# A vision-transformer layer on one core: new orders in the front and the expert loop, a one-hot routing with the picks innermost, row numbers in one plane of 16-bit floats

## The chip, the core and the metric

The kernel runs on one core of a Trainium2 chip. The core has five engines with a queue each: PE (TensorE, matrix products), DVE (VectorE), ACT (ScalarE), POOL (GpSimd) and SP (SyncE, which here only issues DMAs). Each queue runs its instructions in program order; engines wait for each other through semaphores. The metric is the device time of one execution in microseconds (us), the median of several runs.

## The reference

One layer on 8 images of 64 x 64 x 3: patches at three scales along a Hilbert curve become 256 tokens and a class token per image (2056 rows of 192); then a state-space convolution, and a mixture of 8 experts of which each row uses 2.

```python
h = tok(x, W0..W2, Wf, idx0..idx2)            # (8, 256, 192): gathers, three projections, interpolation
h = concat([cls_tok, h])                      # (8, 257, 192)
K = einsum('dn,dnl->dl', CB, exp(dA * l)).real
h = h + irfft(rfft(layernorm(h)) * rfft(K))   # a causal convolution per channel
x = layernorm(h)
top_p, top_i = top_k(softmax(x @ w_gate), 2)  # two experts of 8 for each row
h = h + sum over the two of top_p * (gelu(x @ w_fc[e]) @ w_proj[e])      # 192 -> 768 -> 192
```

## The kernel before, in words

**Front** (0 to 89 us). POOL gathers the pixels: `raw2` (2 gathers), `raw1` (8), `raw0` (two halves of 16, semaphores `raw0a_in` and `raw0b_in`, L581). PE turns and projects them (level 2, level 1, level 0); ACT copies results out of PSUM. Beside that ACT and DVE build the tables of the convolution (`xtab`: 32 exponentials `xenvelopes` at L659, sines at L665, products `part_done` at L932), and PE makes the kernel's transform `khat`. `by_image(half)` (L701, ACT) regroups half of `raw0` as soon as its gathers have landed; from there `turn_level0`, `fused` and the normalization of that half follow.

**Convolution** (89 to 134 us). For four pairs of images: a forward transform, products with `khat` on DVE, an inverse transform, all with 128x384 matmuls in 32-bit floats.

**Logits and routing** (to 171 us). Per pair, the normalized rows are turned on PE and multiplied with the gate (`turn_x`, `logit_strips`, `logits_back`); the 8 rows of the last position come on their own. The routing on DVE picks two experts for each row, ranks the picks (PE, L1531 and L1535) and finds for each of 40 blocks of 128 slots which row stands in which slot. For that, every one of 34 picks per partition (17 tiles, two picks) becomes a one-hot over the 40 blocks (`ohb`, L1226), the same multiplied with the row number (`mvb`, L1227), and a one-hot over the 128 slots (`ohs`, L1231); 34 matmuls of `ohs` with `mvb` (L1541) give the row of each slot. Row numbers are split in two planes of 8 bits, as 16-bit floats with 8 bits of mantissa. The result is `idx` (L1248).

**Rows through memory.** SP writes the base result to `out` (L547, L548) and the normalized rows, with the gates behind them, to `x_rows` (L553, L554; 1.65 MB). POOL gathers the rows of a block from `x_rows` by `idx` (L612), and adds results to `out` (L621); its first gather waits for `idx_ready` and for the end of the `x_rows` write (`x_out`).

**Expert loop** (176 to 342 us). Per block: `turn_rows`, `up` (10 matmuls, L1559), GELU on ACT (L854), `turn_hidden`, a split of the hidden values in a high and a low half of 16 bits (ACT L857, DVE L1279), `down` (18 matmuls), the gate (L1272), the scatter. The weights are split the same way, in 24 **units** (three for each expert: two of 128x768, one of 128x1152): ACT writes the high half (`high_parts`, L778), DVE the low half (`low_parts`, L1056), counted by the semaphore `piece_low`. Units 0 to 8 are split ahead of the loop, the others in iterations 1 to 7 of it, in the order that the table `UNIT_SLOTS` gives; block 8 waits for all 24.

**Buffers of the units.** An expert's three units are loaded into one of three rooms, `UNIT_ROOM = [0, 0, 1, 0, 2, 1, 0, 2]`. SP loads a unit when the unit before it in the same room has been split. Expert 3 uses room 0 after expert 1, so the load of unit 11 waits for the low half of unit 5:

```python
before = [m for m in range(e) if UNIT_ROOM[m] == UNIT_ROOM[e]]
if before:
    sp.wait_ge(piece_low, 3 * before[-1] + n % 3 + 1)
...
unit_loads_of(3)
sp.wait_ge(h2_ready, B)
sp.wait_ge(h2last_ready, 1)
...
sp.wait_ge(gates_ready, 1)
sp.wait_ge(xlow_ready, B // 2 + 1)
```

The first of the last two pairs stands ahead of the writes to `out`, the second ahead of those to `x_rows`.

Of the kernel before, what the change touches and what calls it, by code (L numbers as in the profile page):

```python
# [26 lines left out]
BF16 = mybir.dt.bfloat16  # L27
# [42 lines left out]
READY_UNITS = 9  # L70
UNIT_SLOTS = {i: (7 + 2 * i, 8 + 2 * i) for i in range(1, 7)} | {7: (21, 22, 23)}
# [19 lines left out]
def shape_constants():  # L91
# [19 lines left out]
    ids = np.stack([(rows + 1) % 256, (rows + 1) // 256], -1) * valid[:, :, None]  # L111
    put("ids", np.concatenate([ids, ids], 1).reshape(P, -1))
# [66 lines left out]
def vit_layer(nc, t, out):  # L179

    with ExitStack() as ctx:
# [52 lines left out]
        pos_i = sb("pos_i", [P, 2, TILES], I32)  # L234
        blk_i = sb("blk_i", [P, 2, TILES], I32)
        slt_i = sb("slt_i", [P, 2, TILES], I32)
        blk_f = sb("blk_f", [P, 2 * TILES], BF16)
        slt_f = sb("slt_f", [P, 2 * TILES], BF16)
# [6 lines left out]
        slotv = sb("slotv", [P, 2 * NBLK])  # L245
        gsel = sb("gsel", [P, 2, NE])
        gate = sb("gate", [P, XS_RING])
        pick_consts = stats[:, :, :].rearrange("p k n -> p (k n)").bitcast(BF16)
        iota16, ids16 = pick_consts[:, 0:P], pick_consts[:, P:P + 4 * TILES]
# [80 lines left out]
        ohs = ohs_f.bitcast(BF16).rearrange("p (k s) -> p k s", s=P)  # L330
        ohb_f, at = view(sroom, at, [P, TILES * NBLK])
        ohb = ohb_f.bitcast(BF16).rearrange("p (k s) -> p k s", s=NBLK)
        mvb_f, at = view(sroom, at, [P, 2 * TILES * NBLK])
        mvb = mvb_f.bitcast(BF16).rearrange("p (k c s) -> p k c s", c=2, s=NBLK)
# [101 lines left out]
        xt_ps, xt_sb, logit_ps = sem("xt_ps"), sem("xt_sb"), sem("logit_ps")  # L436
        strip_ps, strip_sb, lg_ready = sem("strip_ps"), sem("strip_sb"), sem("lg_ready")
        gate_zero, norm_ready, parts_ps, parts_sb = sem("gate_zero"), sem("norm_ready"), sem("parts_ps"), sem("parts_sb")
        gap_ready, gexp_ready, gates_ready = sem("gap_ready"), sem("gexp_ready"), sem("gates_ready")
# [200 lines left out]
        def _(act):  # L640
# [33 lines left out]
            def level12_patches():  # L674
# [4 lines left out]
                act.wait_ge(t1_ps, 1)  # L679
                nc.scalar.activation(t1.rearrange("p b s -> p (b s)"), pf[0:96, 2048:3072], ACT.Copy).then_inc(t1_sb, 1)  # L680

            def level12():
# [5 lines left out]
                                     ACT.Identity, bias=tb[:, 1:2]).then_inc(y2_sb, 1)  # L688
                act.wait_ge(y1_ps, 1)
# [28 lines left out]
            def khat_inputs():  # L718
# [3 lines left out]
                                     ACT.Copy).then_inc(kt_ready, 1)  # L722
                act.wait_ge(khat_ps, 1)
# [4 lines left out]
            def fused(half):  # L728

                for c in range(4):  # L730
                    act.wait_ge(h_ps, 4 * half + c + 1)
                    ins = nc.scalar.activation(h[:, half, 2 * c:2 * c + 2, :].rearrange("p b d -> p (b d)"),
                                               ps[:, 4 * half + c, 0:2 * D], ACT.Copy)
                    ins.then_inc(h_sb if half else h_copied, 1)
# [101 lines left out]
            x_turned(2)  # L836
            strips(2)
            second_norm(3)
            x_turned(3)
            strips(3)  # L840
            high_parts(6, 7)
            x_high(B // 2)
            act.wait_ge(xt_ps, B // 2 + 1)
            nc.scalar.activation(xt_last[:, 0], ps[:, 6, 0:B], ACT.Copy)
            nc.scalar.activation(xt_last[0:D2, 1], ps[0:D2, 7, 0:B], ACT.Copy).then_inc(xt_sb, 1)
            high_parts(8)

            act.wait_ge(gap_ready, 1)
            nc.scalar.activation(rs[:, 5], rs[:, 4], ACT.Exp).then_inc(gexp_ready, 1)

            def gelu(i, par):
# [3 lines left out]
                                     ACT.Gelu_apprx_tanh, scale=fc_back).then_inc(hs_ready, 1)  # L855
                act.wait_ge(ht_ps, i + 1)
                nc.scalar.activation(hh[:, par].rearrange("p (k n) -> p k n", k=2), ps[:, 2:4, 0:H // 2], ACT.Copy, scale=h_scale).then_inc(hh_ready, 1)  # L857


            for i in range(NBLK):  # L860
                high_parts(*UNIT_SLOTS.get(i, ()))
                gelu(i, i % 2)
# [3 lines left out]
        def _(dve):  # L866
# [110 lines left out]
            dve.wait_ge(zs_ps, 1)  # L977
            v.tensor_copy(z_shared[ROW0:P, :], ps[ROW0:P, 6, 0:D]).then_inc(zs_sb, 1)
# [3 lines left out]
            part_done(3)  # L982
            dve.wait_ge(zs_sb, 1)
# [26 lines left out]
            own.inc(v.tensor_copy(ident16[:, :], ident))  # L1010

# [142 lines left out]
            low_parts(3, 4)  # L1154
# [5 lines left out]
            low_parts(5)  # L1160
# [3 lines left out]
            own.inc(v.tensor_copy(iota16, C["iota_s"]))  # L1164
            own.inc(v.tensor_copy(ids16, C["ids"]))


            own.inc(v.tensor_copy(ltri16[:, :], C["ltri"]))
            own.inc(v.memset(ones16[:, :], 1.0))
            own.inc(v.memset(ohb16[:, TILES], 0.0))  # L1170
            pair_logits(3)
            own.sync()
            dve.wait_ge(logit_ps, B // 2 + 1)
            own.inc(v.tensor_copy(lg[0:B, 2 * B], ps[0:B, 7, 0:NE]))
# [38 lines left out]
            own.link(v.tensor_scalar(cnt[:, 3], cnt[:, 3], float(P), None, ALU.mult))  # L1213
            own.link(v.tensor_tensor(rt[:, 0], rank[:, 0:TILES], bc(cnt[:, 3], 1, TILES), ALU.add))
# [5 lines left out]
            own.link(v.tensor_copy(pos_i[:, :, :], pos[:, :, :]))  # L1220
            own.inc(v.tensor_scalar(blk_i[:, :, :], pos_i[:, :, :], 7, None, ALU.arith_shift_right))
            own.link(v.tensor_scalar(slt_i[:, :, :], pos_i[:, :, :], P - 1, None, ALU.bitwise_and))
            own.inc(v.tensor_copy(blk_f[:, :], blk_i[:, :, :].rearrange("p k j -> p (k j)")))
            own.link(v.tensor_copy(slt_f[:, :], slt_i[:, :, :].rearrange("p k j -> p (k j)")))
# [436 lines left out]
```

## Time and profile before

| | |
|---|---|
| median of 3 runs | 357.76 us (357.52 to 359.44) |
| the profiled execution: time, span | 357.56 us, 355.7 us |
| busy: PE, DVE, POOL, ACT | 272.1, 232.5, 188.2, 171.8 us |
| mean granted clock of PE | 0.89 of full speed |
| moved by DMA | 35.46 MB |

The span runs from the first to the last instruction of the profiled execution; its time has 1.86 us more around that. Busy shares are means over stages with different limits; what a change is worth is read in its stage.

### The profile page before, as it was taken

How to read it: one execution, taken by the hardware profiler on the slowest of the kernel's cores; microseconds unless marked ns; L12 is line 12 of the kernel's file. 1: busy time of each engine (PE TensorE's matmuls, PEld its weight loads, DVE VectorE, ACT ScalarE, POOL GpSimd, SP SyncE). 2: the span in 40 equal slices, each digit the busy share in tenths (PEclk: the TensorE clock that was granted, in tenths of full speed). 3: DMA queues.
4: the chain of work that ended last, by engine and by line, in shares of the span. 5: the costliest groups of instructions: out<-in, count | busy, mean ns of one | idle time of the engine just before them, and what ended most of it. 6: DMA issues, size and time to landing. Idle time of an engine off the chain costs nothing.

```text
span 355.7 us, 7094 instructions
## 1 busy us (share of the span) xinstructions
PE 272.1 (76%) x2334; PEld 205.9 (58%) x2334; DVE 232.5 (65%) x535; ACT 171.8 (48%) x269; POOL 188.2 (53%) x151
## 2 busy tenths in 40 slices
PE   0523983978999997312278988999999999999960
PEld 0412943856555654112156766878887888788840
DVE  4999977245799987699649896445544554455430
ACT  5957676325450387510057784444444444444430
POOL 3888788760201333500607765667665766666431
PEclk9975585999999999555599999999999999999996
DMA  4993190830605223756447512333242333231300
GB/s 127 309 292 134 19 348 12 276 100 2 155 1 157 68 87 90 217 179 191 110 149 200 138 26 36 48 51 50 32 56 45 47 41 53 41 50 18 32 2 0
DMA packets 22815, 35.46 MB, mean 100 GB/s; under 512 B 5350, under 2 KB 16092, under 8 KB 22782
## 3 DMA queue, kind: packets, MB, share of 16 engines
q1 hardware_dynamic: 13406, 26.77, 24.5%
q0 software_dynamic: 9088, 7.65, 14.3%
q10 hardware_dynamic: 288, 0.59, 0.5%
q8 instruction: 22, 0.36, 0.4%
q14 instruction: 11, 0.09, 0.1%
HBM read 29.40 MB, written 7.16 MB: 103 GB/s over the span
## 4 chain that ended last, share of the span: by engine, by line
PE 64%; DVE 17%; ACT 9%; DMA 5%; issue 3%; POOL 0%; POOLq 0%; DVEq 0%; SPq 0%
PE ps L1559 18%; PE ps L1574 10%; PE ps L1582 7%; PE ps L1481 6%; PE ps L1569 5%; PE ps L1440 4%; ACT wroom L659 2%; DMA stage<-w_proj 2%; DVE wroom L1056 2%; PE ps L1333 2%; PE ps L1551 2%; ACT wroom L670 2%; PE ps L1350 2%; PE ps L1318 1%; DVE sroom L1231 1%
## 5 line engine op out<-in xcount | busy, mean ns | idle before, releaser
L621 POOL DMA_INDIRECT out<-sroom,idx x40 | 63.4, 1586 | 55.8 <-DVE sroom L1272 33.9
L1559 PE MATMUL ps<-wroom,sroom 128*128 x400 | 72.9, 330 | 5.8 <-DVE sroom L1257 3.4
L1279 DVE SCALAR_TENSOR_TENSOR sroom<-ps,wsc,sroom 128x768 f16<-128x768 f32 x40 | 40.7, 1018 | 41.6 <-ACT sroom L857 41.6
L612 POOL DMA_INDIRECT sroom<-x_rows,idx x40 | 46.5, 1163 | 34.4 <-DVE idx L1248 22.5
L857 ACT ACTIVATE sroom<-ps,wsc 128x768 f16<-128x768 f32 x40 | 36.0, 900 | 54.5 <-PE ps L1582 54.5
L854 ACT ACTIVATE sroom<-ps,wsc 128x768 f32<-128x768 f32 x40 | 35.9, 898 | 48.8 <-PE ps L1559 48.8
L1559 PEld LDWEIGHTS ps<-wroom,sroom 128*128 128x128 f16 x400 | 38.5, 99 | 29.9 <-issue 9.3
L581 POOL DMA_INDIRECT sroom<-px,id_sb x32 | 43.2, 1349 | 9.8 <-issue 9.8
L1574 PE MATMUL ps<-wroom,sroom 128*128 x480 | 46.5, 247 | 0.2 <-DVE sroom L1279 0.2
L1574 PEld LDWEIGHTS ps<-wroom,sroom 128*128 128x128 f16 x480 | 37.5, 98 | 3.1 <-issue 0.5
L588 POOL TENSOR_TENSOR rstd<-veps,mhalf 128x2 f32<-128x2 f32 (+3 forms) x11 | 9.7, 882 | 51.2 <-DVE veps L972 51.0
L1272 DVE TENSOR_SCALAR sroom<-ps,gate 128x192 f32<-128x192 f32 x40 | 16.7, 418 | 29.8 <-PE ps L1574 28.4
L1582 PE MATMUL ps<-cst,sroom 128*128 128x128 f32 x240 | 33.0, 274 | 1.4 <-ACT sroom L854 1.4
L1582 PEld LDWEIGHTS ps<-cst,sroom 128*128 128x128 f32 x240 | 26.3, 141 | 2.2 <-ACT sroom L854 2.1
L1569 PE MATMUL ps<-wroom,sroom 128*128 x240 | 26.6, 246 | 1.1 <-ACT sroom L857 1.1
L1440 PE MATMUL ps<-uroom,fwd_sb 128*128 128x384 f32 x64 | 21.5, 489 | 0.8 <-DVE sroom L1086 0.8
L1481 PE MATMUL ps<-sroom,inv_sb 128*128 128x384 f32 x64 | 21.5, 488 | 0.0
L1569 PEld LDWEIGHTS ps<-wroom,sroom 128*128 128x128 f16 x240 | 19.5, 98 | 1.6 <-issue 1.3
L1440 PEld LDWEIGHTS ps<-uroom,fwd_sb 128*128 128x128 f32 x64 | 12.0, 190 | 9.7 <-DVE sroom L1086 1.4
L1551 PE MATMUL ps<-ident,sroom 128*128 128x128 f16 x120 | 13.4, 221 | 5.3 <-DMA sroom<-x_rows,idx 5.3
L1257 DVE COPY sroom<-ps 128x384 f16<-128x384 f16 x40 | 13.9, 348 | 4.5 <-PE ps L1551 4.5
L1481 PEld LDWEIGHTS ps<-sroom,inv_sb 128*128 128x128 f32 x64 | 11.9, 190 | 8.1 <-issue 0.7
(272 smaller groups left out, 451.2 us busy)
## 6 DMA issues: line engine op xcount, KB each, us to landing
stage<-w_fc SPq DMA_DIRECT2D x5, 512.0 KB, 5.4
stage<-w_proj SPq DMA_DIRECT2D x5, 512.0 KB, 5.9
stage<-w_proj SPq DMA_DIRECT2D x4, 576.0 KB, 4.9
uroom<-w_fc SPq DMA_DIRECT2D x4, 512.0 KB, 8.5
uroom<-w_proj SPq DMA_DIRECT2D x4, 512.0 KB, 4.4
x_rows<-sroom SPq DMA_DIRECT2D x2, 800.0 KB
sroom<-w_fc SPq DMA_DIRECT2D x4, 384.0 KB, 3.3
sroom<-w_fc SPq DMA_DIRECT2D x8, 192.0 KB, 4.4
```

The costliest lines, as they stand in the source:

```text
L581: nc.gpsimd.indirect_dma_start(raw0[:, half, g * B * 3:(g + 1) * B * 3], None, t["px0"], bass.IndirectOffsetOnAxis(ap=id0[:, half * GP + g ...
L612: nc.gpsimd.indirect_dma_start(xs[:, r, :], None, x_rows, bass.IndirectOffsetOnAxis(ap=idx[:, i:i + 1].bitcast(U32), axis=0), bounds_check ...
L621: nc.gpsimd.indirect_dma_start(out_rows, bass.IndirectOffsetOnAxis(ap=idx[:, i:i + 1].bitcast(U32), axis=0), o_sb[:, i % O_RING, :], None, ...
L854: nc.scalar.activation(hs[:, par].rearrange("p (k n) -> p k n", k=2), ps[:, 0:2, 0:H // 2], ACT.Gelu_apprx_tanh, scale=fc_back).then_inc(h ...
L857: nc.scalar.activation(hh[:, par].rearrange("p (k n) -> p k n", k=2), ps[:, 2:4, 0:H // 2], ACT.Copy, scale=h_scale).then_inc(hh_ready, 1)
L1279: v.scalar_tensor_tensor(out=hl[:, par].rearrange("p (k n) -> p k n", k=2), in0=ps[:, 2:4, 0:H // 2], scalar=h_scale, in1=hh[:, par].rearr ...
L1440: ins = mm(ps[:, 2 * f + k, 0:2 * D], lhsT=fwd[:, m, kt * P:(kt + 1) * P], rhs=u[:, m, 2 * c:2 * c + 2, :], start=m == 0, stop=m == 1)
L1481: ins = mm(ps[:, y_bank(c) + lt, 0:2 * D], lhsT=inv[:, kt, lt * P:(lt + 1) * P], rhs=yhat[:, kt, 2 * c:2 * c + 2, :], start=kt == 0, stop= ...
L1559: ins = mm(ps[:, half, 0:H // 2], lhsT=x3[:, par, x * P:(x + 1) * P], rhs=fc16[:, bass.ds(e * H + (w * N_FC + half * (H // 2)), H // 2)], ...
L1569: mm(ps[:, 5 + par, 0:D], lhsT=hh[:, par, k * P:(k + 1) * P], rhs=pj16[:, bass.ds(e * HT * D + (N_PJ + k * D), D)], start=k == 0, stop=False)
L1574: ins = mm(ps[:, 5 + par, 0:D], lhsT=hidden[:, par, k * P:(k + 1) * P], rhs=pj16[:, bass.ds(e * HT * D + k * D, D)], start=False, stop=k = ...
L1582: ins = nc.tensor.transpose(ps[:, 2 + k // 3, (k % 3) * P:(k % 3 + 1) * P], hs[:, par, k * P:(k + 1) * P], ident)
```

## The change

It has four parts.

- **Order of the front**: on ACT the copy of level 1's patches, and level 1 itself, move past the sines and the exponentials; on PE level 2 goes before level 1's transposes, the convolution kernel's products and `kt` go before `turn_level0(0)`; the second half of `fused` uses the PSUM banks 0 to 3 and waits neither for `khat` nor for the scales; `zs` is copied after the four `part_done`.
- **Order of the logits**: the split of units 3 and 4 on DVE (their low halves) moves behind the last pairs' statistics, that of unit 5 behind the routing; `second_norm(3)` goes before `strips(2)`; the last position's logits go through banks 2 and 3, before the last pair's; four small constants are made earlier.
- **Routing**: the one-hots stand as slots x picks with the 17 picks innermost, so `iota16` holds each number 17 times (ACT writes it, L861 of the change); row numbers are one 16-bit float with 11 bits of mantissa, above 1023 as a negative number; block and slot come from two float steps in place of integer shifts; `idx` from four small instructions; the experts' one-hot `gsel_e` moves behind `idx`.
- **Order of the loop**: units 0 to 10 are split ahead of block 0's end, the others two per iteration, one between GELU and high copy (ACT) or gates and output (DVE) and one behind; `turn_rows(0)` goes behind the reading of block 0's expert number.

```diff
-READY_UNITS = 9
-UNIT_SLOTS = {i: (7 + 2 * i, 8 + 2 * i) for i in range(1, 7)} | {7: (21, 22, 23)}
+READY_UNITS = 11
+def units_beside(i):
+    first = READY_UNITS + 2 * i
+    return [n for n in (first, first + 1) if n < UNITS]
...
-    ids = np.stack([(rows + 1) % 256, (rows + 1) // 256], -1) * valid[:, :, None]
+    ids = np.where(rows < HALF_ROWS, rows + 1, HALF_ROWS - 1 - rows) * valid
...
-            level12_patches()
-            xsines(0)
-            xsines(1)
-            xsines(2)
-            xsines(3)
-            level12()
+            level1_patches()
+            for k in range(4):
+                xsines(k)
+            level2()
             xenvelopes()
+            level1()
+            by_image(0)
             level12_fused()
-            by_image(0)
+            khat_inputs()
             turned(0, 0, B)
             fused(0)
-            khat_inputs()
+            khat_copies()
             by_image(1)
...
             x_turned(2)
+            second_norm(3)
             strips(2)
-            second_norm(3)
             x_turned(3)
...
             mean_times_root(2, n2, norm_ready)
-            low_parts(3, 4)
             n3 = second_stats(3)
             pair_logits(1)
             mean_times_root(3, n3, norm_ready)
             last_positions()
             pair_logits(2)
-            low_parts(5)
+            low_parts(3, 4)
...
-            own.link(v.tensor_tensor(ohb, bc(iota16[:, 0:NBLK], 1, 2 * TILES), bc(blk_f[:, :], 2, NBLK), ALU.is_equal))
-            own.inc(v.tensor_tensor(mvb, bc(ohb, 2, 2), bc(ids16.rearrange("p (k c) -> p k c", c=2), 3, NBLK), ALU.mult))
+            own.link(v.tensor_tensor(ohb, bc(iota16[:, 0:NBLK], 1, 2), bc(blk_k, 2, NBLK), ALU.is_equal))
+            own.inc(v.tensor_tensor(mvb, ohb, bc(ids_k, 2, NBLK), ALU.mult))
             for n in range(2):
-                picks = slice(n * TILES, (n + 1) * TILES)
-                v.tensor_tensor(ohs[:, picks], bc(iota16, 1, TILES), bc(slt_f[:, picks], 2, P),
-                                ALU.is_equal).then_inc(pick_ready, 1)
+                v.tensor_tensor(ohs[:, n], iota16, bc(slt_k[:, n], 1, P), ALU.is_equal).then_inc(pick_ready, 1)
...
-            low_parts(6, 7, 8)
+            low_parts(5, 6, 7)
             turned(0, 0)
             gates(0)
+            low_parts(8, 9, 10)
             turned(1, 1)
             gates(1)
             hidden(0)
+            low_parts(*units_beside(0)[0:1])
             for i in range(1, NBLK):
-                low_parts(*UNIT_SLOTS.get(i, ()))
                 if i + 1 < NBLK:
                     turned(i + 1, (i + 1) % 2)
                     gates(i + 1)
+                low_parts(*units_beside(i - 1)[1:2])
                 output(i - 1)
+                low_parts(*units_beside(i)[0:1])
                 hidden(i)
...
-            turn_rows(0)
             units_of_expert(0)
             e_before = expert(0)
+            turn_rows(0)
             up(0, e_before, 0)
```

**Where the instructions stand.** On DVE before the change, from the third pair's logits to those of the last pair and the first step of the picks (L1056 is `low_parts`, here unit 5):

```order
L1112 COPY lg<-ps 128x2x16 [waits logit_ps]
L1056 SCALAR_TENSOR_TENSOR wroom<-stage,wsc,wroom 128x1152 [waits piece_high]
L1161 MEMSET lg 128x8
L1162 MEMSET sroom 128x1000
...
L1112 COPY lg<-ps 128x2x16 [waits logit_ps]
L1174 COPY lg<-ps 8x8 [waits logit_ps,vec_own]
L1181 TENSOR_REDUCE rs<-lg 128x17 [waits vec_own,lg_ready]
```

Unit 5's low half stands ahead of the whole routing. On DVE with the change, first the same place (L1077 is `low_parts`), then the end of the routing, from the row numbers on:

```order
L1133 COPY lg<-ps 128x2x16 [waits logit_ps]
L1077 SCALAR_TENSOR_TENSOR wroom<-sroom,wsc,wroom 128x768 [waits piece_high] x2
L1181 MEMSET lg 128x8
L1182 MEMSET sroom 128x1000
...
L1261 TENSOR_TENSOR idx<-ps,idx_f 128x40 [waits vec_own]
L1263 TENSOR_TENSOR sroom<-cst,blk_e 128x320
L1264 TENSOR_TENSOR sroom<-sroom,cnt 128x320
L1265 TENSOR_REDUCE late<-sroom 128x40 [waits vec_own]
L1266 TENSOR_SCALAR blk_si<-late 128x40 [waits vec_own]
L1077 SCALAR_TENSOR_TENSOR wroom<-stage,wsc,wroom 128x1152 [waits piece_high]
L1077 SCALAR_TENSOR_TENSOR wroom<-uroom,wsc,wroom 128x768 [waits piece_high] x2
```

Units 3 and 4 stand where unit 5 stood, and unit 5 (the 128x1152 one in `stage`) behind `blk_si`. On SP, with the change, the loads of expert 3 (units 9, 10, 11) and what is issued behind them; the same rows stand there before it, with other line numbers:

```order
L538 DMA sroom<-w_fc 128x768 [waits piece_low]
L541 DMA sroom<-w_fc 64x768 [waits piece_low]
L541 DMA sroom<-w_fc 64x768
L543 DMA stage<-w_proj 128x1152 [waits piece_low]
L556 DMA out<-hroom 128x8x192 [waits h2last_ready,h2_ready]
L556 DMA out<-hroom 128x8x192
L557 DMA out<-h_last 8x192
L562 DMA x_rows<-sroom 128x8x200 [waits xlow_ready,gates_ready]
L562 DMA x_rows<-sroom 128x8x200
L563 DMA x_rows<-sroom 8x200
L538 DMA hroom<-w_fc 128x768 [waits base_out]
```

Nothing moved here; the wait of the fourth row is for six low halves. On ACT before the change, from the patches of level 1 (L677) to `by_image(1)` (second L701):

```order
L677 ACTIVATE hroom<-sroom 128x768 [waits raw1_in]
L680 ACTIVATE sroom<-ps 96x1024 [waits t1_ps]
L665 ACTIVATE wroom<-wroom 128x1536 [waits xfrac_ready] x4
L687 ACTIVATE sroom<-ps,tb_sb 64x8x16 [waits edge_zero,y2_ps,tokw_in]
L690 ACTIVATE sroom<-ps,tb_sb 64x512 [waits y1_ps]
L659 ACT_TABLE_LOAD
L659 ACTIVATE wroom<-sroom 128x192 x32
L695 ACTIVATE sroom<-ps 64x1536 [waits z_ps]
L701 ACTIVATE hroom<-sroom 128x384 [waits raw0a_in]
...
L724 ACTIVATE khat<-ps 128x768 [waits khat_ps]
L725 ACTIVATE k<-ps 8x384
L701 ACTIVATE hroom<-sroom 128x384 [waits raw0b_in]
```

And with the change, from the same place (L686) to the second `by_image` (second L713):

```order
L686 ACTIVATE hroom<-sroom 128x768 [waits raw1_in]
L674 ACTIVATE wroom<-wroom 128x1536 [waits xfrac_ready] x4
L694 ACTIVATE sroom<-ps,tb_sb 64x8x16 [waits edge_zero,y2_ps,tokw_in]
L697 ACTIVATE sroom<-ps 96x1024 [waits t1_ps]
L668 ACT_TABLE_LOAD
L668 ACTIVATE wroom<-sroom 128x192 x32
L702 ACTIVATE sroom<-ps,tb_sb 64x512 [waits y1_ps]
L713 ACTIVATE hroom<-sroom 128x384 [waits raw0a_in]
...
L739 ACTIVATE khat<-ps 128x768 [waits khat_ps]
L740 ACTIVATE k<-ps 8x384
L713 ACTIVATE hroom<-sroom 128x384 [waits raw0b_in]
```

Level 1 (`y1_ps`) moved behind the 32 exponentials; `by_image(1)` still stands behind the copies of `khat`.

## Rows read from the trace of the kernel before

**Rows 1.** The page's first line, and its shares of the chain that ended last.

```profile
span 355.7 us, 7094 instructions
...
PE 64%; DVE 17%; ACT 9%; DMA 5%; issue 3%; POOL 0%; POOLq 0%; DVEq 0%; SPq 0%
```

**Rows 2.** The chain that ended last, around the loop: start us, us, what.

```profile
171.31 2.88 DMA sroom<-x_rows,idx
...
175.21 0.92 issue
176.13 3.09 PE ps L1559 x10
...
219.56 1.62 PE ps L1559 x10
...
338.01 1.62 PE ps L1559 x10
```

**Rows 3.** Timeline of ACT in the front: start, us, line, shapes.

```profile
48.98 8.21 ACT L659 ACTIVATE wroom<-sroom 128x192 f32<-128x192 f32 x32
...
80.55 0.57 ACT L701 ACTIVATE hroom<-sroom 128x384 f32<-128x384 f32 x1
```

**Rows 4.** Timeline of POOL: last gather of raw0, first gather of the loop.

```profile
75.08 0.94 POOL L581 DMA_INDIRECT sroom<-px,id_sb  x1 [0.30 <-issue]
...
171.31 1.10 POOL L612 DMA_INDIRECT sroom<-x_rows,idx  x1 [22.49 <-DVE idx L1248]
```

**Rows 5.** Line L581: from a gather's start to its landing.

```profile
DMA to landing us min/median/max: 2.3/4.2/6.3
```

**Rows 6.** Timeline of DVE ahead of the routing.

```profile
131.69 2.92 DVE L1056 SCALAR_TENSOR_TENSOR wroom<-sroom,wsc,wroom 128x768 f16<-128x768 f32 x2
...
142.57 1.40 DVE L1056 SCALAR_TENSOR_TENSOR wroom<-stage,wsc,wroom 128x1152 f16<-128x1152 f32 x1
...
148.93 0.30 DVE L1181 TENSOR_REDUCE rs<-lg 128x17 f32<-128x136 f32 x1
```

**Rows 7.** Timeline of DVE in the routing and behind it.

```profile
158.43 1.57 DVE L1226 TENSOR_TENSOR sroom<-stats,blk_f 128x1360 bf16<-128x1360 bf16 x1
160.04 2.99 DVE L1227 TENSOR_TENSOR sroom<-sroom,stats 128x2720 bf16<-128x2720 bf16 x1
162.95 4.75 DVE L1231 TENSOR_TENSOR sroom<-stats,slt_f 128x2176 bf16<-128x2176 bf16 x2
...
170.31 0.18 DVE L1248 CAST idx<-idx_f 128x40 int32<-128x40 f32 x1
...
171.45 0.18 DVE L1252 TENSOR_SCALAR blk_si<-idx_f 128x40 int32<-128x40 f32 x1
...
174.85 0.36 DVE L1257 COPY sroom<-ps 128x384 f16<-128x384 f16 x1
```

**Rows 8.** Timeline of SP's issues: unit 11, the writes to out and x_rows.

```profile
143.99 0.33 SPq L534 DMA_DIRECT2D stage<-w_proj  x1
...
145.50 3.09 SPq L548 DMA_DIRECT2D out<-h_last  x1
155.09 0.99 SPq L553 DMA_DIRECT2D x_rows<-sroom  x2
```

**Rows 9.** Stretches: us, busy by engine, granted clock, DMA share, GB/s.

```profile
144.00:153.00 9.00, 2.34 (x23) 1.01 (x23) 5.84 (x21) 4.16 (x10) 3.51 (x4) 0.50 0.79 242
...
157.00:159.00 2.00, 0.00 (x0) 0.00 (x0) 1.83 (x9) 0.00 (x0) 0.00 (x0) 0.50 1.04 327
```

**Rows 10.** Line L612 from 150 to 175 us: from a gather's start to its landing.

```profile
DMA to landing us min/median/max: 2.9/6.0/6.3
```

**Rows 11.** Timeline of PE: the slot products' second half, and two blocks' `up`.

```profile
167.75 1.31 PE L1541 MATMUL ps<-sroom 128*128 128x80 bf16 x17 [1.02 <-DVE sroom L1231]
...
186.18 1.80 PE L1559 MATMUL ps<-wroom,sroom 128*128 x10 [0.27 <-issue]
...
191.37 1.80 PE L1559 MATMUL ps<-wroom,sroom 128*128 x10 [0.83 <-DVE sroom L1257]
```

More of the change, by code:

```diff
@@ L688, in level12, with level1 @@
                                      ACT.Identity, bias=tb[:, 1:2]).then_inc(y2_sb, 1)
+                act.wait_ge(t1_ps, 1)
+                nc.scalar.activation(t1.rearrange("p b s -> p (b s)"), pf[0:96, 2048:3072], ACT.Copy).then_inc(t1_sb, 1)
+            def level1():
                 act.wait_ge(y1_ps, 1)
@@ L732, in fused @@
                     ins = nc.scalar.activation(h[:, half, 2 * c:2 * c + 2, :].rearrange("p b d -> p (b d)"),
-                                               ps[:, 4 * half + c, 0:2 * D], ACT.Copy)
+                                               ps[:, c, 0:2 * D], ACT.Copy)
                     ins.then_inc(h_sb if half else h_copied, 1)
@@ L836, in _ @@
             x_turned(2)
+            second_norm(3)
             strips(2)
-            second_norm(3)
             x_turned(3)
+            act.wait_ge(xt_ps, B // 2 + 1)
+            nc.scalar.activation(xt_last[:, 0], ps[:, 2, 0:B], ACT.Copy)
+            nc.scalar.activation(xt_last[0:D2, 1], ps[0:D2, 3, 0:B], ACT.Copy).then_inc(xt_sb, 1)
+            x_high(B // 2)
             strips(3)
[L841 to L846, printed above, removed]
+            act.wait_ge(xlow_ready, B // 2)
+            nc.scalar.activation(iota16, bc(C["iota_s"], 2, TILES), ACT.Copy).then_inc(iota_ready, 1)
+            high_parts(*range(6, 9))
             act.wait_ge(gap_ready, 1)
             nc.scalar.activation(rs[:, 5], rs[:, 4], ACT.Exp).then_inc(gexp_ready, 1)
+            high_parts(9, 10)
             def gelu(i, par):
@@ L1323, in _ @@
                 bounds(n)
-            pe.wait_ge(byb1_ready, 1)
-            for b in range(B):
-                k = 2048 + b * P
-                ins = nc.tensor.transpose(pf[0:96, k:k + P], byb1[:, b].rearrange("p g c -> p (g c)"), ident)
-            ins.then_inc(t1_ps, 1)
             pe.wait_ge(tokw_in, 16 * TOKEN_LOADS)
@@ L1335, in _ @@
             ins.then_inc(y2_ps, 1)
+            pe.wait_ge(byb1_ready, 1)
+            for b in range(B):
+                k = 2048 + b * P
+                ins = nc.tensor.transpose(pf[0:96, k:k + P], byb1[:, b].rearrange("p g c -> p (g c)"), ident)
+            ins.then_inc(t1_ps, 1)
             for n in range(4, 7):
@@ L1365, in _ @@
             ins.then_inc(z_ps, 1)
-            turn_level0(0)
-            for n in range(10, 14):
-                bounds(n)
             pe.wait_ge(ytab_ready, 1)
             pe.wait_ge(xtab_ready, 4)
-            pe.wait_ge(t0_sb, 1)
             pe.wait_ge(zs_sb, 1)
@@ L1387, in fused @@
                         at = P * half
-                        ins = mm(ps[:, 4 * half + c, m * D:(m + 1) * D], lhsT=tok[:, 2 * c + m, at:at + P],
+                        ins = mm(ps[:, c, m * D:(m + 1) * D], lhsT=tok[:, 2 * c + m, at:at + P],
                                  rhs=zt[:, 2 * c + m, :], start=True, stop=True)
                     ins.then_inc(h_ps, 1)
-            pe.wait_ge(z_sb, 2)
-            pe.wait_ge(edge_zero, 3)
-            fused(0)
-            for n in range(14, 2 * BOUND_PIECES):
+            for n in range(10, 13):
                 bounds(n)
@@ L1403, in _ @@
             ins.then_inc(kt_ps, 1)
+            turn_level0(0)
+            for n in range(13, 15):
+                bounds(n)
+            pe.wait_ge(t0_sb, 1)
+            pe.wait_ge(z_sb, 2)
+            pe.wait_ge(edge_zero, 3)
+            fused(0)
             pe.wait_ge(kt_ready, 1)
@@ L1413, in _ @@
             mm(ps[0:B, 6, D:2 * D], lhsT=C["ones"], rhs=sm[:, 13], start=True, stop=True).then_inc(khat_ps, 1)
+            for n in range(15, 2 * BOUND_PIECES):
+                bounds(n)
             pe.wait_ge(trace_ready, 1)
```

116 lines of the change are left out of this document (60 added, 56 removed).

## The prediction

> **What bounds the kernel now.** I read the page first: the chain that ended last is 64% PE, 17% DVE, 9% ACT, 5% DMA [rows 1]. So PE matters most, but not everywhere, and the change touches four stretches that have to be read each for itself. The chain itself says where PE is not the bound: between the routing and the loop stands a gather of 2.88 us, then 0.92 us of issue, and only at 176.13 the first `up` [rows 2]. The timeline of POOL names what released that gather: it had stood 22.49 us and went at 171.31, behind `idx` on DVE, which began at 170.31 and took 0.18 [rows 4, 7]. So up to there DVE's routing sets the end, from the logits on. The second thing that this gather needs, the end of the write to `x_rows`, was early: SP issued it from 155.09 [rows 8], and the stretch 157 to 159 still moves 327 GB/s [rows 9], so its 1.65 MB are through about 5.0 us after they start, around 161. The routing had some 10 us of slack over it. That slack is what the change uses up.
>
> **The change, part by part.** Sums are made against the profiled execution's 357.56 us, 0.06% under the median.
>
> Front. Level 1 goes behind the 32 exponentials (8.21 us) [rows 3], which so start earlier. What follows can come forward only as far as `by_image(1)` allows, and that waits for `raw0`: its last gather starts at 75.08, and lands 2.3 to 6.3 us later, median 4.2 [rows 4, 5], so 77.4 to 79.3 by the shorter two, against a start of 80.55 before [rows 3]. The gain is 1.25 to 3.15, or nothing if the landing takes the longest, 6.3. I take **-2.2**, the middle of the first two. The gathers themselves are not moved.
>
> Logits. Units 3 and 4 cost DVE 2.92 us at 131.69, ahead of the last pair's statistics [rows 6]; they move behind them, to where unit 5 stood. The last logits can come at most 2.92 earlier and at least not at all (PE and ACT stand between). **-2.0**, nearer the upper end, since DVE is what that pair's normalization waits for.
>
> Routing. The three one-hot steps take from 158.43 to 167.70, 9.27 us [rows 7]. From 1360 elements in 1.57 and 2720 in 2.99 follow 1.04 ns for one element and 0.15 us fixed: one element per cycle. `mvb` halves to 1360. At the old rate the new steps take 1.57 + 1.57 + 4.75 + 0.04 = 7.93, a gain of 1.34. Now all operands are 16-bit with the pick innermost, none broadcast along it; the nearest row for that, a 16-bit copy of 384 in 0.36, gives (0.36 - 0.15) / 384 = 0.55 ns [rows 7]. At half the time for an element it is 0.86 + 0.86 + 2.45 = 4.17, a gain of 5.1. I take this end. Three small steps fewer at 0.18 [rows 7] and a hand-over each are -0.6, PE's 17 products with 40 columns in place of 80 (1.31 us [rows 11]) at most -0.6, taken as -0.1. **-5.8**, or -2.0 at the old rate. On the rate the Trainium skill speaks in "VectorE: DVE Perf Modes", The perf-mode tier table: `tensor_tensor` on 16-bit operands in SBUF runs at twice the rate of one element per cycle. By its table alone the steps of before would have run so too, and the trace has them at 1.04 ns; read so, the new layout is worth only the smaller `mvb` and the small steps, the -2.0.
>
> The hold. This is what decides. The load of unit 11 waits for six low halves, so for unit 5's, and the writes to `out` and to `x_rows` stand behind it in SP's queue (front, order of SP). Before, unit 5 was split at 142.57 for 1.40 us, and SP issued the load at 143.99, the writes to `out` by 148.59, those to `x_rows` from 155.09, when the gates were there [rows 6, 8]. With the change unit 5 is split behind `blk_si`, the last step of the routing, so unit 11, `out` and `x_rows` all start after it, and POOL's first gather waits for the end of `x_rows`. Nothing in that is circular; it is only late. Before, `blk_si` ended at 171.63 [rows 7], 0.32 after the gather had started. Now from `blk_si`'s end: the split 1.40 [rows 6]; unit 11 and `out`, 0.59 + 1.57 MB, which took most of the stretch 144 to 153 (2.18 MB at 242 GB/s, 9.0 us at a DMA share of 0.79: between 7.1 and 9.0), 8.1; `x_rows` 1.65 MB at 327 GB/s, 5.0 [rows 9]; the last bytes' landing between 0 and 1.78 (2.88 from the gather's start to its landing, less its 1.10 on POOL [rows 2, 4]), 1.0; from the release to the gather 0.8, as from 170.49 to 171.31 [rows 4, 7]. Together 16.3, and 0.32 before: **+16.6**, between 14.6 and 18.3. All of the first three gains sits in when `blk_si` ends, so it counts in full beside this.
>
> First gather. Expert 4 is loaded right behind the writes, so the gather meets it. Alone it landed in 2.88 [rows 2]; those of the loop's start reach a median of 6.0 and at most 6.3 [rows 10]. **+2.5**, between 0 and 3.4. In the Trainium skill, "DMA: Bandwidth & Descriptors", Queues, rings and completion order, each DMA engine takes turns between the queues that have work; against one other queue that would double the 1.78 us of moving, +1.8, and the sum would be 362.8.
>
> Block 0's registers. The 0.92 us of issue [rows 2] get behind the gather's wait, since `turn_rows(0)` now stands after them: **-0.8**, between 0 and -0.92.
>
> Loop. Blocks 0 to 8 take 219.56 - 176.13 = 43.43 us. In the steady part 30 blocks take 338.01 - 219.56, 3.95 each [rows 2], so 9 would be 35.5 and the splits cost 7.9. In iterations where PE waits only for its issue (0.27) a block with splits is near 4.4; others wait for DVE 0.83 and more (186.18 to 191.37 is 5.2) [rows 11]. Two more units ahead, and DVE's pieces placed so that no step waits for two of them, would give about 5.7 + 7 x 4.45 + 4.15 = 41.0, an estimate: **-2.4**, between 0 and -3. The early units cost nothing ahead of the loop, because DVE and ACT are idle while the writes run; without the hold they would stand on DVE's path to `turned(1)`.
>
> Sum: -2.2 - 2.0 - 5.8 + 16.6 + 2.5 - 0.8 - 2.4 = +5.9, so **363.5 us**.
>
> **The rivals.** *No hold on the path, faster.* If unit 5's low half were done some 15 us before `idx`, `x_rows` would land in time, and only the gains stayed: 357.56 - 2.2 - 2.0 - 5.8 - 0.8 - 2.4 = 344.4. That is the point from which it decides: unit 5 done by about 146 (`idx` near 160.5, less 8.1 + 5.0 + 1.0), against some 163 here (171.63 - 10.0 + 1.40). Against it stands the queue's order, in which nothing lets the writes pass unit 11; for it, nothing in the rows. 3%.
>
> *One-hots at one element per cycle.* The old rows ran so with 16-bit operands; nothing here shows a two-operand step at another rate. +3.8: 367.3. 12%.
>
> *A cheaper hold.* Writes at once and back to back move at 327 GB/s throughout: (2.16 + 1.65) MB in 11.7 in place of 13.1, the gather alone in 2.88: -1.4 - 2.5 = 359.6. For it speaks that SP has no gap between them now. 17%.
>
> *Front and logits give nothing*, because PE or the landing takes their place: +4.2, 367.7. 6%.
>
> **How the numbers follow.** The forecast as worked out, within what the smaller bounds give (360.5 to 366.5), has 62%. The range 359.0 to 368.0 takes in the cheaper hold and both dearer cases, less their outer parts, and leaves out the case without a hold; about 0.85. A measurement of this kernel tells about 0.5% from no change: 355.97 to 359.55. Faster needs the first rival, or the hold and the gather at their low ends with all gains at their high ends: 0.06. Within 0.5% is the lower half of the cheaper hold: 0.09. Slower 0.85.
>
> **What would show it.** SP issuing the writes to `x_rows` right behind unit 5's low half, at about 163, and not at the gates; POOL's first gather at about 178, with `x_out` as its releaser, landed near 183; the first `up` near 184.5. One-hots of 0.86 and 1.2 us (right) or 1.57 and 2.4 (wrong). `by_image(1)` near 78. Blocks of about 4.5 us while splits last. The prediction is wrong if `x_rows` is written before the routing ends, or if the first `up` comes before 180.

## The result, and the profile after

The changed kernel takes 364.6 us (median of 4 runs, 364.32 to 365.1) against 358.06 for the kernel before (4 runs): the ratio is 1.0178, with a 95% interval from 1.0146 to 1.0210. It is 6.5 us slower, 1.1 us above the forecast of 363.5. The rows below are from a profiled execution with a span of 363.0 us, 7.3 more than before.

The page: its first line, and the shares of the chain that ended last, which answer to [rows 1].

```profile
span 363.0 us, 7090 instructions
...
PE 59%; POOL 16%; DVE 7%; DMA 7%; issue 6%; SPq 2%; ACT 1%; POOLq 0%; DVEq 0%
```

DVE's share fell from 17% to 7%, but not because the routing left the chain: between 130 and 178 us DVE still has some 20 us of it, 21 before. The fall is in the front, where the chain now runs through POOL's gathers of pixels (the 16%; DVE has some 20 us up to 90 before, 2 now), and in the loop. What is new behind the routing is DMA and SP's queue: the end now waits there for something that SP issues. The chain itself says what (start us, us, what), from the last step of the routing to the loop's blocks; it answers to [rows 2].

```profile
160.34 0.18 DVE blk_si L1266
160.52 1.34 DVE wroom L1077
161.87 0.33 SPq L543
...
163.39 3.22 SPq L557
...
169.30 6.77 DMA x_rows<-sroom
...
176.96 7.04 DMA sroom<-x_rows,idx
...
185.09 3.40 PE ps L1575 x10
...
191.04 3.00 PE ps L1575 x10
...
226.73 1.62 PE ps L1575 x10
```

This is the hold, link by link: `blk_si`, unit 5's low half, SP's issue of unit 11, the writes, the landing of `x_rows`, and only then the first gather. The timeline of SP shows the queue behind the released load (`stage`, unit 11), where before they stood at 143.99 to 155.09 [rows 8].

```profile
161.87 0.33 SPq L543 DMA_DIRECT2D stage<-w_proj  x1
162.31 1.04 SPq L556 DMA_DIRECT2D out<-hroom  x2
163.39 3.22 SPq L557 DMA_DIRECT2D out<-h_last  x1
166.71 2.55 SPq L562 DMA_DIRECT2D x_rows<-sroom  x2
...
171.60 1.11 SPq L538 DMA_DIRECT2D hroom<-w_fc  x1
```

The table of SP's waits (line, releaser: us in total, times, longest us) has the wait for the low half as one row:

```profile
SPq L543 <- DVE wroom L1077: 36.3, 5, 19.1
```

And the timeline of POOL names what released the first gather, not `idx` as in [rows 4] but the write:

```profile
176.96 1.10 POOL L621 DMA_INDIRECT sroom<-x_rows,idx  x1 [35.02 <-DMA x_rows<-sroom]
```

`idx` was ready at 159.02, 18 us earlier. The routing on DVE, for [rows 6, 7]:

```profile
143.08 0.30 DVE L1195 TENSOR_REDUCE rs<-lg 128x17 f32<-128x136 f32 x1
...
152.20 0.91 DVE L1242 TENSOR_TENSOR sroom<-sroom,blk_f 128x1360 f16<-128x1360 f16 x1
153.14 0.91 DVE L1243 TENSOR_TENSOR sroom<-sroom,stats 128x1360 f16<-128x1360 f16 x1
153.97 2.62 DVE L1246 TENSOR_TENSOR sroom<-sroom,slt_f 128x2176 f16<-128x2176 f16 x2
...
158.82 0.20 DVE L1261 TENSOR_TENSOR idx<-ps,idx_f 128x40 int32<-128x40 f32 x1
```

Each part of the change gained what it does: the first reduction comes 5.85 us earlier (148.93 to 143.08), and the three one-hot steps take 4.39 us (152.20 to 156.59) in place of 9.27. The front's share of that is seen on ACT, where `by_image(1)` [rows 3] starts 3.49 earlier, released by the last pixels:

```profile
77.06 0.59 ACT L713 ACTIVATE hroom<-sroom 128x384 f32<-128x384 f32 x1 [1.03 <-DMA sroom<-px,id_sb]
```

The reader can add it up, within rounding, to the 7.3 us by which the span grew. All are differences of starts on the path, after less before:

| stretch | forecast | measured | from |
|---|---|---|---|
| front, to `by_image(1)` | -2.2 | -3.5 | 80.55 to 77.06 |
| logits, to the first reduction | -2.0 | -2.4 | 148.93 to 143.08, less the front |
| routing, to the end of `blk_si` | -5.8 | -5.3 | 22.70 to 17.44 |
| hold, from there to the first gather | +16.6 | +16.8 | -0.32 to 16.44 |
| first gather | +2.5 | +4.2 | 2.88 to 7.04 |
| from its landing to the first `up` | -0.8 | -0.9 | 1.94 to 1.09 |
| blocks 0 to 8 | -2.4 | -1.8 | 43.43 to 41.64 |
| the rest | 0 | +0.1 | 136.14 to 136.27 |

### The profile page after: what moved, and what is told of

Its sections match the earlier page's. It is cut to its first block, busy times and chain, and to the rows that moved or that the text cites. A ratio compares the mean times of both kernels' runs of the same rounds, so it can differ in the third digit from the quotient of the medians.

```text
span 363.0 us, 7090 instructions
## 1 busy us (share of the span) xinstructions
PE 276.9 (76%) x2334; PEld 208.6 (57%) x2334; DVE 226.1 (62%) x531; ACT 174.5 (48%) x270; POOL 183.2 (50%) x151
## 3 DMA queue, kind: packets, MB, share of 16 engines
q0 software_dynamic: 9088, 7.65, 14.2%
## 4 chain that ended last, share of the span: by engine, by line
PE 59%; POOL 16%; DVE 7%; DMA 7%; issue 6%; SPq 2%; ACT 1%; POOLq 0%; DVEq 0%
PE ps L1575 19%; POOL sroom L590 11%; PE ps L1590 11%; PE ps L1598 7%; PE ps L1498 6%; PE ps L1585 5%; PE ps L1457 4%; POOL sroom L586 3%; DMA sroom<-x_rows,idx 2%; PE ps L1567 2%; DMA x_rows<-sroom 2%; DMA id_sb<-id 1%; DVE wroom L1077 1%; SPq L557 1%; PE ps L1557 1%
## 5 line engine op out<-in xcount | busy, mean ns | idle before, releaser
L630 POOL DMA_INDIRECT out<-sroom,idx x40 | 64.3, 1607 | 59.9 <-DVE sroom L1286 42.3
L1575 PE MATMUL ps<-wroom,sroom 128*128 x400 | 74.4, 335 | 2.4 <-issue 1.8
L621 POOL DMA_INDIRECT sroom<-x_rows,idx x40 | 43.2, 1079 | 46.9 <-DMA x_rows<-sroom 35.0
L590 POOL DMA_INDIRECT sroom<-px,id_sb x32 | 42.1, 1317 | 9.8 <-issue 9.8
L1590 PE MATMUL ps<-wroom,sroom 128*128 x480 | 46.5, 247 | 0.1
L1567 PEld LDWEIGHTS ps<-ident,sroom 128*128 128x128 f16 x120 | 10.2, 100 | 31.3 <-DMA sroom<-x_rows,idx 26.0
L1585 PE MATMUL ps<-wroom,sroom 128*128 x240 | 26.6, 246 | 1.1 <-ACT sroom L875 1.1
```

The source lines that it names most:

```text
L590: nc.gpsimd.indirect_dma_start(raw0[:, half, g * B * 3:(g + 1) * B * 3], None, t["px0"], bass.IndirectOffsetOnAxis(ap=id0[:, half * GP + g ...
L621: nc.gpsimd.indirect_dma_start(xs[:, r, :], None, x_rows, bass.IndirectOffsetOnAxis(ap=idx[:, i:i + 1].bitcast(U32), axis=0), bounds_check ...
L630: nc.gpsimd.indirect_dma_start(out_rows, bass.IndirectOffsetOnAxis(ap=idx[:, i:i + 1].bitcast(U32), axis=0), o_sb[:, i % O_RING, :], None, ...
L1575: ins = mm(ps[:, half, 0:H // 2], lhsT=x3[:, par, x * P:(x + 1) * P], rhs=fc16[:, bass.ds(e * H + (w * N_FC + half * (H // 2)), H // 2)], ...
L1585: mm(ps[:, 5 + par, 0:D], lhsT=hh[:, par, k * P:(k + 1) * P], rhs=pj16[:, bass.ds(e * HT * D + (N_PJ + k * D), D)], start=k == 0, stop=False)
L1590: ins = mm(ps[:, 5 + par, 0:D], lhsT=hidden[:, par, k * P:(k + 1) * P], rhs=pj16[:, bass.ds(e * HT * D + k * D, D)], start=False, stop=k = ...
```

## The experiments

Each kernel was timed beside the kernel before on the same chip; ratios are to that one, with 95% intervals. The theory is the hold: unit 5's late low half keeps SP's queue, and with it `x_rows`. The rivals are that the loss comes from the loop's new order or from the gather's contention.

**Unit 5's low half early again, in the changed kernel.**

```diff
             pair_logits(2)
-            low_parts(3, 4)
+            low_parts(3, 4, 5)
...
-            low_parts(5, 6, 7)
+            low_parts(6, 7)
```

> The changed kernel with one edit undone: unit 5's low half stands again ahead of the routing, with those of units 3 and 4 (three splits there, two behind blk_si). Theory (the hold): SP releases unit 11, out and x_rows at about 143 in place of 161.87, the write to x_rows ends by about 158, and the first gather goes 0.8 us after idx, near 161.2, not at 176.96. It lands in about 3 us as in the kernel before, since expert 4's loads are through. The first up starts near 165.2 in place of 185.09, so 364.6 - 19.9 + 1 for a costlier start of the loop: 346, between 344.5 and 348. DVE pays 1.4 us for the split ahead of the routing, and that is in it. Rival (the hold is not the cause, the early units and the new loop order are): the first gather still goes late or the loop's first blocks take longer than 41.6 us by what is won, and the time stays over 356.

345.77 us, ratio 0.963 [0.957, 0.969]. One line moved turns a loss of 1.8% into a gain of 3.7%. The timelines of SP and POOL of this run:

```profile
143.09 0.33 SPq L543 DMA_DIRECT2D stage<-w_proj  x1
...
150.63 0.99 SPq L562 DMA_DIRECT2D x_rows<-sroom  x2
...
161.25 1.10 POOL L621 DMA_INDIRECT sroom<-x_rows,idx  x1 [19.41 <-DVE idx L1261]
```

The load is released at 143.09, `x_rows` is issued at 150.63, and the gather is `idx`'s again, 15.7 us earlier. The rival that the new order is to blame is out: with all of the loop's new order left in, the loss is gone. The price of the early split is seen too: the first reduction is at 144.48 there, 1.40 later. One part missed: the gather landed in 4.20 us and not in about 3, so the first `up` started at 166.54 and not near 165.2.

**That edit alone, in the kernel before.**

```diff
             pair_logits(2)
-            low_parts(5)
...
-            low_parts(6, 7, 8)
+            low_parts(5, 6, 7, 8)
```

> The kernel before with that one edit alone: unit 5's low half moves behind blk_si, nothing else is changed. Theory (the hold): blk_si ends 0 to 1.4 us earlier than 171.63, the split takes 1.4, and from its end the first gather is 15.1 us away, as it was in the changed kernel (161.86 to 176.96): near 187. With a landing of 5 to 7 us the first up comes 17 to 20 us later than 176.13, and the time is 376, between 373 and 379. Rival (the changed kernel loses elsewhere): the time moves by less than 8 us.

381.12 us, ratio 1.060 [1.053, 1.067]: the mechanism as expected, the size over it (376, at most 379). The chain of this run:

```profile
171.53 1.33 DVE wroom L1056
172.88 0.33 SPq L534
...
179.68 6.94 DMA x_rows<-sroom
...
187.50 8.23 DMA sroom<-x_rows,idx
...
197.84 3.39 PE ps L1558 x10
```

The gather goes at 187.50, as was worked out (187); but it then takes 8.23 us where 5 to 7 were allowed, and block 0 starts at 197.84, 21.7 later. From there to the end it is 181.3 us against 179.6 before, with a second `up` of 2.87 against 1.80. What was too small is the gather, and the slower start of the loop was not in the sum; the hold was right.

**The place in the queue in place of the time of the split.** SP issues unit 11 behind the writes; DVE's order stays that of the change.

```diff
-            unit_loads_of(3)
+            unit_loads_of(3, (0, 1))
...
             sp.dma_start(rows[NT], xr[0:B, 2 * B, :]).then_inc(x_out, 16)
+            unit_loads_of(3, (2,))
```

> The changed kernel, with SP's queue reordered in place of DVE's: the load of unit 11 is issued behind the writes to out and to x_rows, unit 5's low half stays behind the routing. Theory (it is the place in SP's queue, not the time of the split): x_rows is issued when the gates are there, near 149.5, and the first gather goes 0.8 us after idx, near 159.9. DVE's three splits behind blk_si end near 163.9, so the first up starts near 165 as in the run with the early split: 346, within 1.5 us of that run, the better if the 1.4 us of the split are saved on the routing. Rival (the split itself must be early, because unit 11 and what follows it are needed in the first blocks): the loop's first 9 blocks take 3 us or more over 41.6.

344.14 us, ratio 0.957 [0.951, 0.963], and 344.08 on another chip, 0.960 [0.958, 0.963]. So the split itself may be late; what it must not do is stand in front of the writes. The same row of SP's waits as above is now 17.4 us in total and 10.3 at the longest: SP comes to the wait of unit 11 only when the writes are issued, so it holds none of them:

```profile
SPq L543 <- DVE wroom L1078: 17.4, 4, 10.3
```

The rival (unit 11 is needed early) is out: blocks 0 to 8 take 42.28 us (164.04 to 206.32), 0.6 over 41.64 and not 3, and 0.4 of that is the second `up` (3.38 against 3.00). Here DVE's three splits behind `blk_si` end the wait for block 0, not the gather (the view of PE ends inside the first `up`):

```profile
160.45 3.18 DVE wroom L1078 x3
163.63 0.28 DVE sroom L1272
...
164.04 2.10 PE ps L1576 x6
```

**Fewer bytes ahead of `x_rows`.** In the changed kernel the two waits and the three writes to `out` behind them go behind the writes to `x_rows`.

```diff
-            sp.wait_ge(h2_ready, B)
-            sp.wait_ge(h2last_ready, 1)
...
             sp.dma_start(rows[NT], xr[0:B, 2 * B, :]).then_inc(x_out, 16)
+            sp.wait_ge(h2_ready, B)
+            sp.wait_ge(h2last_ready, 1)
...
```

> The changed kernel with the writes to out issued behind those to x_rows; unit 11 stays ahead of both, unit 5's split stays late. Theory (the length of the hold is the bytes ahead of x_rows' end): 0.59 and 1.65 MB in place of 0.59, 1.57 and 1.65, so the first gather goes about 6 us earlier than 176.96, near 171. It then runs beside the 1.57 MB of out, so it lands no sooner than the 7.04 us that it took, up to 9. Time 359, between 357.5 and 361. Rival (the hold's length is a fixed time of issue and of the last write's way, not bytes): the gather moves by less than 2 us and the time stays over 362.5.

356.58 us, ratio 0.994 [0.991, 0.997], under the 357.5 to 361 that I expected. The gather moved from 176.96 to 172.49, 4.5 us and not 6: the hold is no fixed time, but 1.57 MB fewer are worth less than their share of the 8.1 us that the forecast took (5.9). By itself this run does not tell bytes from issuing, because the three writes to `out` also took 4.3 us of SP's queue (162.31 to 166.61 above). The rates speak for bytes: in the next run, where no load of an expert is mixed in, the DMA share is 1.08 from 164 to 174 us, at 351 GB/s, and 1.57 MB at that rate are 4.5 us. In this chain the write to `x_rows` and the gather read:

```profile
163.52 8.09 DMA x_rows<-sroom
...
172.49 3.36 DMA sroom<-x_rows,idx
```

My expectation for the gather fell: beside the writes to `out`, which SP saw landed only before 175.78, it takes 3.36 us, not 7 or more.

**The first gather without the loads of the experts.** SP waits for its landing before it loads experts 4 to 7.

```diff
+            sp.wait_ge(xs_in[0], 16)
             for e in range(4, NE):
                 unit_loads_of(e)
```

> The changed kernel; only SP waits for the landing of the first gather before it loads the experts 4 to 7. Theory (the first gather took 7.04 us because it shares the DMA engines with the loads of experts 4 and 5, issued from 171.60 to 176.57): now it lands in about 2.9 to 3.4 us, as in the kernel before (2.88) and beside the writes to out (3.36), the first up comes 3.7 to 4.1 us earlier than 185.09 and the time is 360.7, between 359.5 and 362, unless units of expert 4 then come late for the loop. Rival (the gather is slow because it starts behind a long write of the same rows, not because of the loads): it still takes over 6 us, and the time is 364.6 or more.

360.63 us, ratio 1.0026 [1.0003, 1.0049], where the change has 1.0178. The chain of this run:

```profile
176.35 2.78 DMA sroom<-x_rows,idx
...
180.22 3.39 PE ps L1576 x10
...
193.41 8.14 DMA sroom<-x_rows,idx
```

The gather starts within 0.6 us of where it did, and takes 2.78 in place of 7.04: those loads are what slows it. The first `up` came 4.9 us earlier, and so did the end (span 358.1 against 363.0). Behind the first `up` two things cancel: the second `up` took 1.80 and not 3.00, and the loads that were put off now meet a later gather, at 193.41, so that the block that needs it comes 5.53 us behind the one before (199.36 to 204.89), not 4.4.

**The parts alone, in the kernel before.** Front: the diff's lines on ACT, PE and `zs`. Routing: the lines from `_WIDTHS` to `blk_si`, with the 17-fold numbers written by ACT ahead of its last split. Loop: `READY_UNITS`, `units_beside`, the places of the splits and of `turn_rows(0)`, with unit 5 left where it was. The order of the logits was not run alone. What the routing and the loop have beside the lines of the change:

```diff
+            act.wait_ge(xlow_ready, B // 2)
+            nc.scalar.activation(iota16, bc(C["iota_s"], 2, TILES), ACT.Copy).then_inc(iota_ready, 1)
             high_parts(8)
...
-            low_parts(6, 7, 8)
+            low_parts(6, 7)
             turned(0, 0)
             gates(0)
+            low_parts(8, 9, 10)
```

> The kernel before with the front's new orders alone. In the changed kernel the second half's by_image started at 77.06 in place of 80.55, and the convolution began 3.5 us earlier. Theory (the front's gain reaches the end whole, since PE and then DVE set the path up to idx): the ratio to the kernel before is 0.990, that is -3.5 us, between -2.5 and -4. Rival (the gain is eaten at a later wait, the splits on DVE or the writes): under -1.5.

> The kernel before with the routing's part alone (one-hots with the picks innermost, one plane of row numbers, the fewer steps; the 17-fold numbers are built on ACT before its last split). In the changed kernel the routing took 17.4 us in place of 22.7 from the first reduction to blk_si. Theory (all of it reaches the end, as x_rows lands at about 161, before idx is ready near 165.2): -5.2 us, between -4 and -6. Rival (the first gather is now held by x_rows, or ACT's additional step delays the gates): under -3.

> The kernel before with the loop's part alone: units 0 to 10 split ahead of block 0's end, two for each iteration behind that, the registers of block 0 read ahead of its rows. Theory: -0.85 for the registers and -1.8 in the first 9 blocks (as 43.43 became 41.64), -2.6 in all, between -1 and -3.5. Rival (the early splits were free in the changed kernel only because DVE and ACT stood idle in the hold; here units 8 to 10 stand between the first and the second block's rows): 0 to +2.

| part | time | ratio to before |
|---|---|---|
| front | 355.36 | 0.989 [0.985, 0.994] |
| routing | 353.17 | 0.984 [0.978, 0.989] |
| loop | 353.37 | 0.985 [0.979, 0.990] |

Front and routing gave what was expected (-3.8 and -5.8 us by these ratios). The loop gave more, -5.6 by the ratio; by its profile the span is 4.1 shorter, of which 1.2 stand ahead of the first gather, where the edit changes nothing (the spread of the old front, below). The 2.9 that are left lie inside the 1 to 3.5 expected. From the chain of this run:

```profile
170.08 3.74 DMA sroom<-x_rows,idx
...
174.91 3.20 PE ps L1569 x10
...
180.69 1.80 PE ps L1569 x10
...
215.50 1.62 PE ps L1569 x10
```

Blocks 0 to 8 take 40.59 us, 2.84 less than before, where the changed kernel saved 1.79. The second `up` accounts for the difference: 1.80 here, 3.00 with the change. The stretches from the first `up` on (us; busy time of PE, its weight loads, DVE, ACT, POOL; granted clock, DMA share, GB/s), first in the changed kernel, then in this one:

```profile
185.00:191.00 6.00, 5.24 (x19) 2.90 (x19) 3.95 (x8) 2.04 (x2) 0.00 (x0) 0.50 0.58 190
191.00:194.50 3.50, 3.46 (x20) 1.98 (x20) 2.52 (x3) 2.15 (x3) 0.00 (x0) 0.64 0.30 67
```

```profile
174.90:180.60 5.70, 4.23 (x19) 2.24 (x19) 3.90 (x7) 2.46 (x3) 2.03 (x2) 0.75 0.88 284
180.60:184.00 3.40, 3.31 (x32) 2.67 (x33) 2.96 (x6) 2.67 (x4) 0.00 (x0) 1.00 0.44 126
```

With the change PE stays at 0.50 (1.2 GHz) through all of block 0 and into block 1; here block 0 has a mean of 0.75, and block 1 runs at 2.4 GHz. It suggests itself that the idle hold keeps the clock low, but the other runs speak against that: with the whole hold, the run with the gather alone has its second `up` in 1.80, and without a hold, the run with unit 11 behind the rows has it in 3.38 (timelines of PE, start us, us):

```profile
186.17 1.80 PE L1576 MATMUL ps<-wroom,sroom 128*128 x10 [0.71 <-issue]
```

```profile
170.00 3.38 PE L1576 MATMUL ps<-wroom,sroom 128*128 x10
```

**What halves the one-hots.** The kernel before with f16 in place of bf16, in the old order of elements.

```diff
-        ohs = ohs_f.bitcast(BF16).rearrange("p (k s) -> p k s", s=P)
+        ohs = ohs_f.bitcast(F16).rearrange("p (k s) -> p k s", s=P)
```

(and so for `ohb`, `mvb`, `blk_f`, `slt_f` and the constants)

> The kernel before with only the type of the one-hots, block numbers and slots changed, from bf16 to f16; the order of their elements and the count of steps stay. Theory (what halved the time of an element is that the pick stands innermost in all three operands): ohb, mvb and ohs take 1.57, 2.99 and 2.37 us as before. Rival (the type does it): about 0.9, 1.6 and 1.3.

```profile
158.80 1.57 DVE L1226 TENSOR_TENSOR sroom<-stats,blk_f 128x1360 f16<-128x1360 f16 x1
160.41 2.99 DVE L1227 TENSOR_TENSOR sroom<-sroom,stats 128x2720 f16<-128x2720 f16 x1
163.32 4.75 DVE L1231 TENSOR_TENSOR sroom<-stats,slt_f 128x2176 f16<-128x2176 f16 x2
```

To the hundredth as in [rows 7]; the one time taken is 358.07 us. The type does nothing; what is left of the difference in these steps is the order of the elements.

**A version that keeps the gains.** The changed kernel with SP's order `out`, `x_rows`, expert 4, unit 11, and DVE's splits spread over blocks 0 and 1.

```diff
             sp.sem_inc(landed, 1)
-            for e in range(4, NE):
+            unit_loads_of(4)
+            unit_loads_of(3, (2,))
+            for e in range(5, NE):
                 unit_loads_of(e)
...
-            low_parts(5, 6, 7)
+            low_parts(5)
             turned(0, 0)
             gates(0)
-            low_parts(8, 9, 10)
+            low_parts(6, 7)
             turned(1, 1)
             gates(1)
+            low_parts(8, 9, 10)
             hidden(0)
```

> A version meant to keep the change's gains and lose none of them: the changed kernel, in which SP issues out, x_rows, then expert 4, then unit 11, and DVE splits only unit 5 ahead of block 0's rows (units 6 and 7 behind block 0's gates, 8 to 10 behind block 1's). In the run with unit 11 behind the rows, DVE's three splits ended at 163.63 and the first up followed at 164.04; here the gather (159.8 plus about 3) sets it: first up near 163.2, second up not later. 0.5 to 1.5 us under that run's 344.14: 343.2, between 342 and 344.5. Rival (block 1's rows or the weights of expert 4 come late for it): 344.2 to 346.

> The same kernel as the run with unit 11 behind the rows, beside the version above on the same chip: 344.1, within 0.7.

343.82 us (343.47 to 344.83), ratio 0.960 [0.958, 0.963], against 344.08 (343.68 to 344.40) for the other on the same chip: no difference that these 6 runs each can tell. Its first `up` starts at 163.85, not at 163.2. Either is 4% faster than the kernel before and, by the two ratios, 5.7% than the change.

## Why the prediction was right, and where its terms were off

The step that decided, the hold, was right in its place and in its sum: 16.76 us against 16.6, with the chain in the order that the forecast named. That the sum fits to 0.2 is partly luck. The forecast moved 3.81 MB in 13.1 us and had `x_rows` issued near 163. In the run with the gather alone they move faster, at 351 GB/s from 164 to 174, but the 2.15 us before that carry 66 GB/s; with the change `x_rows` is issued only from 166.71, 4.8 us behind the release of unit 11. From that release to the landing of `x_rows` it is 14.2 us, where the forecast's parts give 14.1. So the rival of a cheaper hold had its rate about right (327) and still not the time. Putting unit 5 back, or only moving unit 11 in SP's queue, takes it away; the rival without a hold was priced at 344.4, and the kernels without it measure 343.8 to 345.8. The gains were there all along, 13.8 us by the unrounded differences of the table, and the hold and the slower gather took 20.9.

Front: -3.5 where -2.2 was taken and 3.15 was the bound. The step was right (the last pixels gate `by_image(1)`), the sum mis-sized, and the gain lies outside its bound. The forecast held that the gathers are not moved and used the last one's start before, 75.08; that is 74.20 after, with a landing of 2.83. It goes with the new front: the last gather starts at 74.04 to 74.26 in the eight profiles with the new front and at 74.64 to 75.44 in the five with the old. Why it comes earlier was not tried.

One-hots: half the time for an element, as the forecast chose between its two ends: from 0.91 for 1360 and 1.31 for 2176 follow 0.49 ns. The rival at the old rate is out. In the Trainium skill, "VectorE: DVE Perf Modes", The perf-mode tier table gives `tensor_tensor` on 16-bit operands twice the plain rate; the new rows agree, the rows of before do not, nor does the run with f16 in the old order. In these steps the table's row holds with the picks innermost and not with the broadcast operand innermost.

First gather: +4.2, where +2.5 was taken and 3.4 was the bound; with the front this is the term that left its range. The slow gathers that the bound was read from [rows 10] were themselves later ones of that stretch, not one that meets two experts' loads. The estimate from the Trainium skill ("DMA: Bandwidth & Descriptors", Queues, rings and completion order), +1.8 from queues that take turns, is further off: 5.94 us behind the issue, against 1.78, is over three times and not twice.

Loop: -1.8 where -2.4 was taken, the mechanism right (blocks with splits at 4.34 to 4.53 where 4.45 was expected). What was missing is the clock: the second `up` ran at 1.2 GHz and took 1.2 us more. In the run with the loop alone, where the clock is up as early as before, the order gives 2.84. The registers' 0.85 came as forecast.

## What to carry to other kernels

When an instruction moves, ask first which queue waits for its semaphore, and what else stands in that queue: here a 1.4 us split moved by 18 us, and six writes that have nothing to do with it (three to `out`, three to `x_rows`) went along. A wait for a buffer to come free belongs behind everything in its queue that others need sooner. And a gain that a later wait hides is not lost: time the parts without the wait, and mend that one place.

## What the runs showed of the hardware that was not expected

TensorE's clock rises at the loop's start at a moment that differs from run to run, in the thirteen profiles: by half-microsecond stretches, 2.5 to 3.5 us after the start of the first `up` in four runs (before, the loop alone, unit 5 early, f16 in the old order), 4 to 4.5 in two, 8 to 9.5 in the other seven. Each kernel does the same work there, and neither the hold nor its absence sorts them; it is worth 1.0 to 1.6 us in the second `up` (2.83 to 3.38 in place of 1.80). The cause stays open.

The first gather's landing depends on what it runs beside: 2.78 us with the loads put off; 2.88 (before), 3.74 (the loop alone) and 4.20 (unit 5 early) where SP issues the next load 1.3 to 1.6 us behind its start; 3.36 beside the writes to `out`; and 7.04 and 8.23 behind the loads of two experts. How busy the DMA engines are does not sort these: their share is 0.95 in the gather of 3.36 and 1.02 in that of 7.04. That the loads do it is shown; what in them does it (their direction, their rows of 3 KB and more against 800 bytes, or how much stands in the queues already) was not tried.

The kernel before scatters more than those with the new front. Its runs in the four sets lie between 356.39 and 361.16 us, up to 4.6 apart in one set; the four of the new front alone lie between 355.30 and 355.42, and those of each other kernel with the new front at most 1.6 apart. The chain of the run with the routing alone, which has the old front, passes through a weight load on its way to `khat`; that of the changed kernel passes through POOL's gathers of pixels instead:

```profile
65.14 7.61 DMA stage<-w_proj
72.80 0.63 PE ps L1322 x8
```

```profile
72.95 0.95 POOL sroom L590
...
74.20 2.83 DMA sroom<-px,id_sb
77.06 0.60 ACT hroom L713
```

That the load's varying end is what scatters the old kernel is argued from these chains (7.92 us in the profile before's chain, 7.37 to 7.83 in the four other runs with its front), not shown by a run.
